# Attention scores in two VectorE passes: ScalarE multiplies by the reciprocal deviation between them, and one pass adds beta and finds the maximum

**Trace summary.** How to read it: one execution, slowest core, us unless ns; L and a number is a source line. 1 busy time by engine, 2 the same in 40 slices (tenths; PEclk the granted TensorE clock), 3 DMA queues, 4 the chain that set the end, 5 groups by cost and what they waited for, 6 DMA issues and landing times.

```text
span 7639.5 us, 143564 instructions
## 1 busy us (share of the span) xinstructions
PE 7329.0 (96%) x45405; PEld 6558.6 (86%) x45406; DVE 5056.8 (66%) x8017; ACT 2895.1 (38%) x4875; POOL 907.8 (12%) x1347
## 2 busy tenths in 40 slices
PE   8958999999999999999999999999999999999998
PEld 5547888888889999888779999988778999999998
DVE  6767766677666665577656665577666766567755
ACT  2324335433443334333443334433343333433343
POOL 2330010100110010100111001100111001010011
PEclk9979999999999999999999999999999999999999
DMA  3333446544664445544564446544564445644465
GB/s 119 110 102 137 163 174 198 179 169 162 205 187 144 145 164 178 165 156 161 186 204 143 155 147 192 168 161 161 174 197 158 149 145 186 188 143 146 154 193 165
DMA packets 684166, 1247.69 MB, mean 163 GB/s; under 512 B 50560, under 2 KB 286480, under 8 KB 683920
## 3 DMA queue, kind: packets, MB, share of 16 engines
q1 hardware_dynamic: 584240, 935.24, 37.3%
q0 software_dynamic: 99680, 310.10, 12.3%
HBM read 841.86 MB, written 405.38 MB: 163 GB/s over the span
## 4 chain that ended last, share of the span: by engine, by line
PE 89%; DVE 1%; issue 1%; ACT 0%; DMA 0%; POOL 0%; DVEq 0%; ACTq 0%; POOLq 0%; SPq 0%
PE pair L1755 58%; PE pair L1788 30%; PE pair L1876 1%; DVE wl L1354 1%; PE pair L1857 0%; DVE sil L1357 0%; ACT wh L1109 0%; DVE xl L1354 0%; DMA raw<-hd 0%; DMA part<-x_rows,id_g 0%; POOL out_x L1993 0%; DVE sums L1623 0%; DVE hid L1357 0%; PE pair L1866 0%; ACT sums L1109 0%
## 5 line engine op out<-in xcount | busy, mean ns | idle before, releaser
L1755 PE MATMUL pair<-xh,wh 128*128 128x272 f32 (+2 forms) x9408 | 2503.0, 320 | 43.3 <-issue 18.0
L1755 PE MATMUL pair<-xh,wl 128*128 128x272 f32 (+2 forms) x9408 | 2503.7, 320 | 5.8 <-issue 5.8
L1755 PE MATMUL pair<-xl,wh 128*128 128x272 f32 (+2 forms) x9408 | 2504.1, 320 | 0.0
L1354 DVE TENSOR_TENSOR wl<-raw,wh 128x512 fp32r<-128x512 f32 (+1 forms) x1875 | 1275.4, 700 | 963.6 <-ACT wh L1109 962.1
L1755 PEld LDWEIGHTS pair<-xh,wh 128*128 128x128 f32 x9408 | 1560.1, 188 | 169.2 <-issue 41.1
L1755 PEld LDWEIGHTS pair<-xh,wl 128*128 128x128 f32 x9408 | 1560.8, 189 | 133.4 <-issue 6.0
L1755 PEld LDWEIGHTS pair<-xl,wh 128*128 128x128 f32 x9408 | 1559.0, 188 | 124.3
L1109 ACT ACTIVATE wh<-raw 128x512 fp32r<-128x512 f32 (+1 forms) x1875 | 1149.1, 636 | 1357.8 <-PE pair L1755 653.4
L1788 PE MATMUL pair<-wl,wh 128*128 128x272 f32 (+2 forms) x4704 | 1257.6, 321 | 0.0
L1788 PE MATMUL pair<-wh,wl 128*128 128x272 f32 (+2 forms) x4704 | 1257.3, 321 | 0.0
L1788 PE MATMUL pair<-wh 128*128 128x272 f32 (+2 forms) x4704 | 1140.7, 325 | 53.8 <-DVE wl L1354 40.1
(11 more groups left out here) (253 smaller groups left out, 5486.8 us busy)
## 6 DMA issues: line engine op xcount, KB each, us to landing
raw<-in_L_ffn_w SPq DMA_DIRECT2D x226, 1024.0 KB, 7.7
raw<-hd SPq DMA_DIRECT2D x720, 272.0 KB, 3.6
hd<-hid SPq DMA_DIRECT2D x112, 1088.0 KB, 4.4
hd<-sil SPq DMA_DIRECT2D x112, 816.0 KB, 6.8
raw<-w2s SPq DMA_DIRECT2D x256, 256.0 KB, 3.2
w2v<-in_L_ffn_w POOLq DMA_DIRECT2D x113, 512.0 KB, 3.6
xg<-in_L_ffn_w POOLq DMA_DIRECT2D x113, 512.0 KB, 4.3
w2s<-w2v POOLq DMA_DIRECT2D x112, 512.0 KB, 5.1
```

What stands on the lines that cost most here:

```text
L1354: return V.tensor_tensor(out, a, b, ALU.subtract)
L1755: mm = pe.matmul(to[:, c, 0:hi - lo], entry(w, e)[:, ks], x[:, e, k, lo:hi], start=begin and k == 0 and i == 0, stop=k == KH - 1 and i == ...
```

**Old kernel.**

| | us |
|---|---|
| median of 3 runs | 7640.91 (7623.68 to 7661.85) |
| span of the profiled execution | 7639.5 |
| TensorE busy | 7329.0 (96%) |
| VectorE busy | 5056.8 (66%) |
| ScalarE busy | 2895.1 (38%) |
| GpSimd busy | 907.8 (12%) |

**Task.**

```
kv  = ctx @ W_k.T + b_k
out = layernorm(x) @ kv                       # for each batch
sim = (out @ kv.T) * 1024 ** -0.5
sim = (sim - mean(sim)) * rsqrt(var(sim) + 1e-6) * ln_gamma + ln_beta   # over the last axis
x   = x + softmax(sim)
h   = layernorm(x)
p, i = top_k(softmax(h @ gate_w), 2);  p = p / sum(p)
x   = x + sum over the two of p * ((silu(h @ w1[i]) * (h @ w3[i])) @ w2[i])
```

**Modification.** The step `scores` keeps only its first pass on VectorE, (sim - mean) * gamma. A new step `scale` has ScalarE multiply the tile by the reciprocal deviation. A new step `shift` has VectorE write the negated sum -(z + beta) and reduce it by minimum in the same instruction, which gives the negated maximum; the exponential reads the tile with scale -1. A memset of one column precedes each `shift`. The order of the steps changes with it, `x1` of tile 3 among them.

```diff
@@ -549,10 +552,16 @@
                     nc.scalar.activation(pr[:, :, :], lg[:, :, :], ACT.Exp).then_inc(s_pe, 1)
                 elif what in ("outA", "outB"):
                     n = put(g0, n, oT[:, int(what == "outB"), :], ring[:, n % RING, :])
+                elif what == "scale":
+
+                    act.wait_ge(s_rss, b * BT + t + 1)
+                    act.wait_ge(s_z1, b * BT + t + 1)
+                    nc.scalar.activation(z[:, t % 2, :], z[:, t % 2, :], ACT.Copy, scale=rs_s[:, t % 2:t % 2 + 1]
+                                         ).then_inc(s_zs, 1)
                 elif what == "exp":
                     act.wait_ge(s_nmx, b * BT + t + 1)
                     nc.scalar.activation(z[:, t % 2, :], z[:, t % 2, :], ACT.Exp, bias=nmx[:, t % 2:t % 2 + 1],
-                                         accum_out=esum[:, t % 2:t % 2 + 1]).then_inc(s_exp, 1)
+                                         scale=-1.0, accum_out=esum[:, t % 2:t % 2 + 1]).then_inc(s_exp, 1)
                 elif what == "turn2":
                     for h in range(2):
                         n = put(g0, n, x2T[:, t % 2, 4 * h:4 * h + 4, :],
@@ -617,11 +626,13 @@
                     zt = z[:, i, :]
                     V.scalar_tensor_tensor(out=zt, in0=simp[:, i, :], scalar=mv_s[:, i, 0:1], in1=gam[:, :],
                                            op0=ALU.subtract, op1=ALU.mult).then_inc(s_z1, 1)
-                    dve.wait_ge(s_rss, b * BT + t + 1)
-                    dve.wait_ge(s_z1, b * BT + t + 1)
-                    step(V.scalar_tensor_tensor(out=zt, in0=zt, scalar=rs_s[:, i:i + 1], in1=bet[:, :],
-                                                op0=ALU.mult, op1=ALU.add))
-                    V.tensor_reduce(nmx[:, i:i + 1], zt, AX.X, ALU.max, negate=True).then_inc(s_nmx, 1)
+                elif what == "shift":
+
+                    dve.wait_ge(s_zs, b * BT + t + 1)
+                    V.memset(scaled[:, i:i + 1], 0.0)
+                    zt = z[:, i, :]
+                    V.tensor_tensor_reduce(out=zt, in0=zt, in1=bet[:, :], scale=-1.0, scalar=MOST, op0=ALU.add,
+                                           op1=ALU.min, accum_out=nmx[:, i:i + 1]).then_inc(s_nmx, 1)
                 elif what == "x1":
                     dve.wait_ge(s_exp, b * BT + t + 1)
                     step(V.reciprocal(rsum[:, i:i + 1], esum[:, i:i + 1]))
@@ -797,15 +808,16 @@
 
 
 
-UNIT_STEPS = [("sim", 0, 2), ("scores", 0, 0), ("exp", 0, 0), ("choices", 0, 0), ("ranks", 0, 0), ("scores", 0, 1),
-              ("places", 0, 0), ("x1", 0, 0), ("ctxT", 1, 0), ("stats", 0, 2), ("x2", 0, 0), ("exp", 0, 1),
-              ("sim", 0, 3), ("kvT", 1, 0), ("turn2", 0, 0), ("xstats", 1, 0), ("x1", 0, 1), ("norm", 1, 0),
-              ("kv", 1, 0), ("norm", 1, 1), ("logits", 0, 0), ("turn1", 1, 0), ("norm", 1, 2), ("turn1", 1, 1),
-              ("turn1", 1, 2), ("norm", 1, 3), ("turn1", 1, 3), ("scores", 0, 2), ("stats", 0, 3), ("x2", 0, 1),
-              ("exp", 0, 2), ("outA", 1, 0), ("turn2", 0, 1), ("outB", 1, 0), ("scores", 0, 3), ("x1", 0, 2),
-              ("logits", 0, 1), ("exp", 0, 3), ("sim", 1, 0), ("x1", 0, 3), ("sim", 1, 1), ("x2", 0, 2),
-              ("stats", 1, 0), ("x2", 0, 3), ("stats", 1, 1), ("turn2", 0, 2), ("turn2", 0, 3), ("logits", 0, 2),
-              ("logits", 0, 3)]
+UNIT_STEPS = [("sim", 0, 2), ("scores", 0, 0), ("scale", 0, 0), ("choices", 0, 0), ("ranks", 0, 0), ("scores", 0, 1),
+              ("scale", 0, 1), ("shift", 0, 0), ("exp", 0, 0), ("places", 0, 0), ("shift", 0, 1), ("x1", 0, 0),
+              ("ctxT", 1, 0), ("stats", 0, 2), ("x2", 0, 0), ("exp", 0, 1), ("sim", 0, 3), ("kvT", 1, 0),
+              ("turn2", 0, 0), ("xstats", 1, 0), ("x1", 0, 1), ("norm", 1, 0), ("kv", 1, 0), ("norm", 1, 1),
+              ("logits", 0, 0), ("turn1", 1, 0), ("norm", 1, 2), ("turn1", 1, 1), ("turn1", 1, 2), ("norm", 1, 3),
+              ("turn1", 1, 3), ("scores", 0, 2), ("scale", 0, 2), ("stats", 0, 3), ("shift", 0, 2), ("x2", 0, 1),
+              ("exp", 0, 2), ("outA", 1, 0), ("turn2", 0, 1), ("outB", 1, 0), ("scores", 0, 3), ("scale", 0, 3),
+              ("x1", 0, 2), ("logits", 0, 1), ("shift", 0, 3), ("exp", 0, 3), ("sim", 1, 0), ("x2", 0, 2),
+              ("sim", 1, 1), ("stats", 1, 0), ("x1", 0, 3), ("stats", 1, 1), ("x2", 0, 3), ("turn2", 0, 2),
+              ("turn2", 0, 3), ("logits", 0, 2), ("logits", 0, 3)]
 
 
 def unit_order(u, last):
```

More of the change, by code:

```diff
@@ L108 @@
 SIM_SCALE = 1024 ** -0.5
+MOST = 3e38
 class Chain:
@@ L179, in attend_and_route @@
         esum = sb("esum", [P, 2])
+        scaled = sb("scaled", [P, 2])
         rsum = sb("rsum", [P, 2])
@@ L234, in attend_and_route @@
         s_z1 = sem("s_z1")
+        s_zs = sem("s_zs")
         s_nmx = sem("s_nmx")
@@ L866 @@
 POOL_STEPS = UNITS + 2 * BT
-DV_PRE = sum(what in ("scores", "x1") for what, t in PROLOGUE)
-DV_STEPS = 2 * BT + 1 + 3 + 5 + 1 + 5 + 2 + 2 + 1 + 4 + 1
+DV_PRE = sum(what == "x1" for what, t in PROLOGUE)
+DV_STEPS = BT + 1 + 3 + 5 + 1 + 5 + 2 + 2 + 1 + 4 + 1
 def experts(nc, w1, w3, w2, out, x2_rows, table, meta, raw13, s_raw13):
```

**Estimate beforehand.** TensorE was taken to bound the kernel after about 600 us, so only the first stage could move. Terms -18 + 18 + 8 gave +8 us; halving the uncertain last term, it said +3 us: 7644 us, range 7618 to 7668.

**Outcome.** Change in run time: +0.40%.

| | before | after |
|---|---|---|
| median, us | 7639.32 (7623.68 to 7661.85, 5 runs) | 7671.66 (7660.05 to 7675.52, 5 runs) |
| ratio | | 1.0040, 95% interval 1.0024 to 1.0056 |
| span of the profiled execution | 7639.5 | 7671.4 |
| last ranks matmul of the first stage starts at | 506.11 | 540.94 |
| from there to the end of the span | 7133.4 | 7130.5 |

The kernel became slower by 0.4%, 32 us, and all of it lies in the first stage: the ranks matmul of the last batch, with which TensorE ends that stage, starts 34.8 us later, and what follows takes about as long as before (2.9 us less, one execution each). Behind that matmul the traces of all seven kernels here lie between 7118.9 and 7134.7 us, so the start of this matmul tells a change of the first stage more sharply than the median.

The account below looks back on a forecast made before the run.

Parts of the forecast that it names:

- The ceiling on the gain: First stage, 32 tiles: VectorE loses about 1.1 us per tile, 35 us in all, 0.46% if every pass were on the path.
- the fear that it would need two sweeps: Fused pass takes 2.4 us instead of 1.3; kernel ends near 7685 us; slower by over 0.5% had chance 0.07.
- 18 us saved in the first half of each group: VectorE sets the pace there, TensorE waiting 6.24 us for x2; tiles 0 and 1 save about 2.2 us a group.
- The late end of a group, as 18 us and 8 us more at batch ends: Next group's first scores begin about 2.3 us later, eight times; about 2 us more at each of four batch ends.
- What was blamed for the delay: Group's second half: tile 3's scaling, shift and exponential run one after another behind the outB eviction, ending some 3 us later.

**Why the prediction was wrong.**

**The main cause.** The change moved x1 of a group's tile 3 behind the statistics of the next group's first tile. VectorE runs its steps strictly in order, so x1 waits for products that it doesn't need; x2 of tile 3 comes late, and TensorE waits 2.5 to 2.8 us for it in each of the eight groups. The 32 logit matmuls after that wait took 5.88 to 6.84 us, where before the change they took 3.73 to 4.66 us. With that order alone in the kernel before, its three VectorE passes kept, the kernel took 7665.94 us against 7637.44, nearly the whole loss of the change (7671.66 against 7639.32 us). With the change's passes kept, x1 back in its place and the scaling of tile 3 ahead of the outB eviction, it took 7643.01 us, a ratio of 1.0002 (0.9992 to 1.0011).

**The sum.** The prediction added 18 us saved, 18 us lost at the ends of groups and 8 us at batch ends, halved the last, and said +3 us; its terms give +4. Measured were +32 us, and +34.8 us at the end of the first stage.

**The ceiling on the gain.** The prediction said that VectorE would lose 35 us and that most of it would be off the path. It lost 42.5 us, with a fused pass of 1.22 us where 1.3 us was estimated. The pass itself was never the trouble, and the fear that it would need two sweeps did not come true.

**18 us saved in the first half of each group.** This step failed. It took one wait of TensorE for x2, 6.24 us, as standing for all eight groups. Before, such waits of 5 or 6 us stand at the three batch ends (at 184, 304 and 420 us) and in the last group (5.23 and 4.64 us); the first group has one of 3.03 us. In the three groups that also prepare a new batch's context TensorE has those matmuls to do and doesn't wait for x2. And at the batch ends little was saved: from the last logit to the transposes of x2 it took 17.6, 18.1 and 16.5 us before and 17.0, 17.1 and 16.3 us after, 0.3 to 1.0 us less where 2.2 us was forecast. By the traces, the reason is that the new order does the fused pass of tile 0 only after the expert choices, which wait for the logits. With x1 back in its place and the scaling moved ahead no gain was measured at all: VectorE's busy time fell by 42.1 us and its idle time grew by 44.1.

**The late end of a group, as 18 us and 8 us more at batch ends.** This is the step that put the time outside the range. Its mechanism was named: x1 of tile 3 behind the next group's statistics, the next scores later. From the start of the next group's products to its first scores it took 8.64 us before (336.01 to 344.65) and 10.43 us after (353.70 to 364.13), 1.8 us more where 2.3 was forecast. What the prediction left out is TensorE's side: outside the batch ends it counted only VectorE's delay. From one start of such products to the next, the time rose by 4.0 to 7.6 us in the six groups between, 5.5 us on average. In the group with the largest rise it went from 53.94 us (336.01 to 389.95) to 61.56 us (353.70 to 415.26): 7.62 us, of which the wait is 2.58, the logits 3.10 and the eight products 1.53. Over the stage TensorE was idle 12.0 us longer and busy 23.0 us longer with the same matmuls, 17.5 us of that in the logits and the small ranks matmuls, at a mean granted clock of 0.84 instead of 0.88. These 35.0 us are the loss, and the 23.0 us of slower matmuls had no term in the sum.

**What was blamed for the delay.** The prediction put it on the scaling, the shift and the exponential that stand one after the other behind the eviction. The scaling did stand there: VectorE waited 9.49 us for it. But with the scaling moved ahead of the eviction the wait fell to 2.64 us, the next wait became 8.44 us, and the kernel took 7672.72 us, no better. The order of x1 hid it. Only with x1 back in place does the scaling count: 7651.72 us with it behind the eviction, 7643.01 us with it ahead.

That a later operation of ScalarE can't pass an eviction that waits is also what the Trainium skill states, in "PSUM — Partial Sum Buffer", section "Engine vs sequencer instructions": the queues of ScalarE, VectorE and GpSimd "are strict FIFO". The trace agrees: the scaling began at 352.69 us, behind the eviction at 352.20, and at 346.25 us in the same group once it was listed ahead of it.

**The clock.** The slow logits ran at the lower level of the granted clock; the two levels are 1.2 and 2.4 GHz. In the 24 us from 352 us, with the wait in them, the mean granted clock was 0.79, and in the 16 us from 336 us before the change, in the same group and without a wait, it was 1.00. But a wait is not needed for it to fall: in another group of the kernel before, from 103 to 116 us, TensorE was busy throughout and the clock was 0.74.

```profile
352.00:376.00 24.00, 21.42 (x87) 15.22 (x86) 16.17 (x29) 8.47 (x12) 7.24 (x11) 0.79 0.50 175
```

```profile
336.00:352.00 16.00, 16.00 (x76) 10.04 (x76) 14.57 (x19) 3.54 (x8) 5.94 (x9) 1.00 0.77 230
```

```profile
103.00:116.00 13.00, 13.00 (x61) 8.96 (x60) 11.72 (x15) 3.31 (x6) 3.39 (x6) 0.74 0.72 216
```

What the runs show is that the order brings the slow logits: the logits and the small ranks matmuls took 78.50 us in the stage before, 96.02 after, 96.52 with the new order alone, and 79.19 with x1 back and the scaling ahead. With x1 back alone, where TensorE waited only 0.96 us, they took 79.79. The Trainium skill describes in "TensorE: Matmul & The Clock Gate", section "HAM oscillation — how this bites in real kernels", how waits between bursts of matmuls make the next burst start at the lower clock. The logits after each wait agree with that; the stretch from 103 us has no such wait, and what lowered the clock there is not shown.

**What stays open.** How the 35 us would split between wait, slow clock and VectorE's later start if each were changed alone. With the logits of tile 2 moved into TensorE's wait and VectorE's order kept, the kernel took 7657.87 us against 7641.95 us of before and the stage ended 12.8 us earlier than in the change, so TensorE's own time is part of it; the second half of the logits was still slow. Also open, as to its proof, is why the passes win nothing once the loss is undone. VectorE's new waits there were for the scaling (25.3 us), for the logits (9.8 us against 0.9 before), for a store of x2 (7.0 us) and for a scatter (5.0 us against 0.9), about the time that the passes saved; no run took one of them away.

**What to carry to other kernels.**

When a pass is split over two engines, read the diff of the order as a change of its own: each engine runs its list in order, so a step that is ready but stands behind one that waits for something else is late by that whole wait. Price a late input by the wait of the engine that sets the pace and by the slower matmuls after it, from rows at either clock; here TensorE's idle time grew by 12.0 us and its busy time by 23.0. Before one wait is multiplied by the number of groups, count the groups that have it. And look at more than one group before two durations are compared: the eight products that took 3.68 us in one group of the kernel before took up to 6.35 us in others.

**What the runs showed of the hardware.**

- A tensor-tensor pass over 128x1024 fp32 that also reduces ran in 1.22 us, as long as the plain reduction alone (1.22 us) and 0.06 us less than the scalar-tensor-tensor pass (1.28 us) of the same shape. It is recorded as a custom instruction with a separate read of the accumulator of 0.08 us.
- The granted clock fell to 0.74 in 13 us in which TensorE was recorded as busy throughout (kernel before, 103 to 116 us), and eight products took 6.22 us there, which at full clock take 3.60 to 3.70 us. With two waits of 0.7 us ahead of them eight products took 6.61 us, so those waits need not be the reason. What set the clock was not isolated.
- The trace put 72.2 us of VectorE's waits down to "issue", since it inferred no releaser for the custom instruction. That the fused pass starts 0.04 us after the end of the scaling (353.83 and 353.87 us) shows what it waited for in that group.
